# A selective-scan block with a spiking layer behind it: softplus in one ScalarE pass, a state moved between engines, layer norm's root on ScalarE, and no engine loop

**Profiler page.** One profiled execution on the slowest core, in us unless ns is written; L12 is line 12 of the kernel. 1 busy time (PEld: TensorE's weight loads), 2 busy tenths in 40 slices (PEclk: granted clock), 3 DMA queues, 4 the chain that ended last, 5 costly groups with the idle time before them and its releaser, 6 DMA issues.

```text
span 4503.0 us, 74479 instructions
## 1 busy us (share of the span) xinstructions
PE 3586.6 (80%) x20244; PEld 2240.9 (50%) x20244; DVE 4078.2 (91%) x4065; ACT 3334.3 (74%) x5686; POOL 4010.6 (89%) x2661
## 2 busy tenths in 40 slices
PE   6788888787887888877878778877878878888876
PEld 3445445554454555555545555545555545445544
DVE  2999999999999999999999999998999999999996
ACT  3777787777777777777777777777777777777774
POOL 3999999889998899988999889998899888999994
PEclk8899999999999989998999989998899998999988
DMA  4223223232233223322232223322232223312310
GB/s 124 69 83 94 79 60 99 85 94 64 78 92 96 78 60 98 91 80 74 76 95 83 78 71 97 87 74 74 71 100 84 74 74 92 98 60 68 109 53 21
DMA packets 189416, 364.40 MB, mean 81 GB/s; under 512 B 27416, under 2 KB 164120, under 8 KB 188960
## 3 DMA queue, kind: packets, MB, share of 16 engines
q1 hardware_dynamic: 188960, 359.12, 27.2%
HBM read 289.84 MB, written 69.21 MB: 80 GB/s over the span
## 4 chain that ended last, share of the span: by engine, by line
POOL 34%; issue 26%; PE 15%; DVE 15%; ACT 7%; DVEq 1%; POOLq 1%; DMA 0%; ACTq 0%; SPq 0%
POOL st L599 28%; DVE st L1054 11%; PE ht L1196 6%; DVE y L1030 2%; POOL y L632 2%; PE work L1267 2%; ACT decay L741 2%; PE work L1233 2%; PE work L1238 1%; PE work L1228 1%; POOL xb L641 1%; POOL st L606 1%; PE work L1274 1%; ACT L931 1%; PE work L1169 1%
## 5 line engine op out<-in xcount | busy, mean ns | idle before, releaser
L1054 DVE TENSOR_TENSOR_SCAN st<-decay,st 128x1024 f32<-128x1024 f32 (+1 forms) x1536 | 2730.3, 1778 | 168.3 <-ACT decay L741 74.8
L599 POOL TENSOR_TENSOR st<-xc,bbc 128x1536 f32<-128x1536 f32 x768 | 2653.5, 3455 | 22.9 <-DMA bbc<-brow 11.0
L741 ACT ACTIVATE decay<-dt,neg_a 128x1024 f32<-128x1024 f32 (+1 forms) x1536 | 1362.0, 900 | 506.8 <-DVE st L1054 504.1
L1196 PE MATMUL ht<-ident,st 128*128 128x128 f32 x9216 | 1372.5, 300 | 444.1 <-DVE st L1054 369.0
L1196 PEld LDWEIGHTS ht<-ident,st 128*128 128x128 f32 x9216 | 1146.4, 154 | 767.9 <-issue 431.9
L1030 DVE SCALAR_TENSOR_TENSOR y<-ht,ct,y 128x512 f32<-128x512 f32 x1536 | 1119.2, 729 | 92.2 <-PE ht L1196 92.0
L632 POOL TENSOR_TENSOR y<-y,weighed 128x512 f32<-128x512 f32 x624 | 794.2, 1273 | 206.5 <-ACT weighed L770 204.0
L770 ACT ACTIVATE weighed<-ht,ct 128x512 f32<-128x512 f32 x624 | 427.0, 684 | 291.2 <-PE ht L1196 289.5
L1169 PE MATMUL work<-tri,conv_w 96*32 96x384 f32 x4608 | 434.8, 512 | 19.1 <-ACT xc L726 13.1
L1233 PE MATMUL work<-xn,win 128*128 128x384 f32 x768 | 343.7, 592 | 130.5 <-DVE volt L1010 100.3
L1228 PE MATMUL work<-xn,win 128*128 128x480 f32 x768 | 355.9, 588 | 4.6 <-ACT xn L873 3.2
(11 more groups left out here) (111 smaller groups left out, 3519.7 us busy)
## 6 DMA issues: line engine op xcount, KB each, us to landing
bbc<-brow SPq DMA_DIRECT2D x192, 768.0 KB, 6.1
tri<-rows_of_xh SPq DMA_DIRECT2D x576, 200.0 KB, 3.9
rows_of_xh<-xhp SPq DMA_DIRECT2D x192, 250.0 KB, 2.6
out_dram<-ot SPq DMA_DIRECT2D x43, 384.0 KB, 4.3
xin<-in_x_dram SPq DMA_DIRECT2D x42, 384.0 KB, 3.3
st<-in_x_dram SPq DMA_DIRECT2D x6, 384.0 KB, 5.9
out_dram<-y SPq DMA_DIRECT2D x4, 384.0 KB, 2.5
brow<-xp SPq DMA_DIRECT2D x48, 24.0 KB, 1.5
```

The lines of the kernel that those rows point to most:

```text
L599: u = g.tensor_tensor(slot, xc[:, kq % 2, :, :], bbc[:, piece_slot(kq, p), n % PIECE, :].unsqueeze(1).to_broadcast([P, DC, T]), ALU.mult)
L741: a.activation(flat(decay[:, :, :])[:, lo:hi], flat(dt[:, (k + ahead) % 2, :, :])[:, lo:hi], ACT.Exp, scale=neg_a[:, n:n + 1]).then_inc(s_ ...
L1054: v.tensor_tensor_scan(state[:, lo:hi], flat(decay[:, :, :])[:, lo:hi], state[:, lo:hi], 0.0 if h == 0 else state[:, lo - 1:lo], ALU.mult, ...
L1196: last = t.transpose(ht[:, m, c * P:(c + 1) * P], st[:, j, c, m * P:(m + 1) * P], ident[:, :])
```

**Old kernel.**

- time, median of 3: 4500.74 us (4500.32 to 4503.28)
- profiled execution: 4504.98 us, span 4503.0 us
- VectorE busy: 4078.2 us (91%)
- GpSimd busy: 4010.6 us (89%)
- TensorE matmul busy: 3586.6 us (80%)
- ScalarE busy: 3334.3 us (74%)
- chain that ended last: GpSimd 34%, issue 26%, TensorE 15%, VectorE 15%, ScalarE 7%
- scans L1054: 2730.3 us, 1536 of them
- GpSimd's scan inputs L599: 2653.5 us, 768 of them
- mean granted clock of TensorE: 0.917

**Reference program.**

```python
xh, z = split(x @ W_in)                       # B=8, 48x48, 256 -> 2 x 512
xc = depthwise_conv3x3(xh)
dt_r, Bp, Cp = split(xc @ W_xproj)            # rank 8, 16 states, 16 states
dt_seq = jax.nn.softplus(dt_r @ W_dt + b_dt)  # [B, 2304, 512]
A = -jnp.exp(A_log)                           # 16 values
dtN = dt_seq @ W_dtN + b_dtN
def step(h, t):                               # over the 2304 positions
    dA = jnp.exp(dt_t[:, :, None] * A)
    h = dA * h + (dtN_t * B_t)[:, None, :] * x_t[:, :, None]
    y = jnp.einsum('bdn,bn->bd', h, C_t) + Dskip * x_t
mu = y.mean(-1); var = ((y - mu) ** 2).mean(-1)
y = ((y - mu) / jnp.sqrt(var + LN_EPS) * ln_g + ln_b) * silu(z)
x = x + y @ W_out + b_out
x = x + lif(_gn(x) @ W.T + b)                 # over the 8 images:
#   v += (h - v) / 2;  spike = v >= 1;  v = 0 where it spiked
```

**Modification.**

- `dt`: two ScalarE passes for each quarter from PSUM (Relu into `xb`, Abs into `dt`), an Exp and a Ln over the whole block in step 9, and GpSimd's addition over the whole block are replaced by one Softplus pass from PSUM for each quarter. The quarters stay where they were, two in step 7 and two in step 8, and at the end of either step the tables of Exp and Ln are loaded again.
- `OWN` loses state 8: its third tile is weighed by ScalarE and added by GpSimd.
- Layer norm: the mean is negated and the inverse root found on ScalarE (Copy, then Ln and Exp with scale -0.5) in place of GpSimd's four small operations, of which the last stays.
- A slot of the spiking layer that began at step 9 took steps 9 and 10; now both halves are charged and fired in step 9, and the second is reset in step 10.
- The engine loop over images 1 to 6 is written out.

The diff, with some lines of context cut:

```diff
@@ -42,6 +42,7 @@
...
 L1_AT = {kc: k for k, taken in L1_SLOTS.items() for kc, _ in taken}
+BOTH_AT = 9
 TO_STEP = {1: 4, 9: 13}
...
@@ -53,7 +54,7 @@
...
 NTD = NT - 1
-OWN = (8, 10, 11,)
+OWN = (10, 11,)
 NWT = NS - len(OWN)
...
@@ -78,12 +79,16 @@
...
 
+def l1_step(a, h):
+
+    return a if a == BOTH_AT else a + h
+
+
 def groups(k, s):
...
     for kc, a in L1_SLOTS.get(k, ()):
-        if s in (a, a + 1):
-            dve.append((L1, f"l{kc}_{s - a}"))
+        dve += [(L1, f"l{kc}_{h}") for h in range(CH) if s == l1_step(a, h)]
         if s == TO_STEP[a]:
...
@@ -236,6 +241,7 @@
...
         ln_rs = sb("ln_rs", [P, NT])
+        eps = sb("eps", [P, 1])
         ln_nb = sb("ln_nb", [P, NT])
...
@@ -273,9 +279,6 @@
...
         s_put = [sem(f"xh{c}_written") for c in range(DC)]
-        s_exp = sem("dt_exp")
-        s_ln = sem("dt_log")
-        s_dt = sem("dt_ready")
         s_brow = sem("b_rows_written")
...
@@ -367,13 +370,9 @@
...
                 iteration(-1, k)
-            for k in range(K):
-                iteration(0, k)
-            with eng.Fori(1, B - 1, 1) as b:
+            for b in range(B):
                 for k in range(K):
                     iteration(b, k)
-            for k in range(K):
-                iteration(B - 1, k)
             for k in range(2):
...
@@ -530,6 +529,7 @@
...
             g.memset(far[:, :], FAR)
+            g.memset(eps[:, :], LN_EPS)
             g.memset(units[:, 0:1], 0.5)
...
@@ -661,23 +661,9 @@
...
                         accumulate_last(b, k, NS - Y_LAG + s, 1)
-                    if s == Y_LAG and POST in do:
-                        pool.wait_ge(s_y, (q0 + 1) * NS * NTD)
-                        pool.wait_ge(s_lnact, q0 * 2 + 1)
-                        hold("pool", pool, b)
-                        g.tensor_scalar(ln_nm[:, :], ln_sum[:, :], -1.0 / D, 0.0, ALU.mult, ALU.add).then_inc(s_lnp, 1)
                     if s == Y_LAG + 1 and POST in do:
-                        pool.wait_ge(s_lnact, q0 * 2 + 2)
-                        hold("pool", pool, b)
-                        g.tensor_scalar(ln_ve[:, :], ln_ss[:, :], 1.0 / D, LN_EPS, ALU.mult, ALU.add).then_inc(s_lnp, 1)
-                        pool.wait_ge(s_lnp, q0 * 4 + 2)
-                        g.tensor_tensor(ln_rs[:, :], ln_ve[:, :], half_neg[:, 0:NT], ALU.pow).then_inc(s_lnp, 1)
-                        pool.wait_ge(s_lnp, q0 * 4 + 3)
+                        pool.wait_ge(s_lnact, q0 * 5 + 5)
                         g.tensor_tensor(ln_nb[:, :], ln_nm[:, :], ln_rs[:, :], ALU.mult).then_inc(s_lnp, 1)
-                    if s == 9 and PRE in do:
-                        pool.wait_ge(s_ln, b * K + k + 2)
-                        p1 = (k + 1) % 2
-                        g.tensor_tensor(dt[:, p1, :, :], xb[:, :, :], dt[:, p1, :, :], ALU.add).then_inc(s_dt, 1)
                     if s == 11 and POST in do:
...
@@ -743,7 +729,7 @@
...
 
-                    act.wait_ge(s_dt, q1 + 1)
+                    await_emptied(act, b, k, f"dt{DC - 1}")
                     await_filled(act, b, k, "dn")
...
@@ -773,20 +759,14 @@
...
                     e = b * (K - 1) + k
-                    act.wait_ge(s_dt, q1 + 1)
+                    await_emptied(act, b, k, f"dt{DC - 1}")
                     need(act, s_cs, e * 2)
+                    hold("act", act, b)
                     if isinstance(b, int) and b <= 0:
...
                     last.then_inc(s_a0, 1)
-
-                def exp_and_log():
-
-                    await_emptied(act, b, k, f"dt{DC - 1}")
-                    a.activation(dt[:, p1, :, :], dt[:, p1, :, :], ACT.Exp, scale=-1.0).then_inc(s_exp, 1)
-                    act.wait_ge(s_exp, q1 + 1)
-                    a.activation(dt[:, p1, :, :], dt[:, p1, :, :], ACT.Ln, bias=1.0).then_inc(s_ln, 1)
 
...
@@ -816,8 +796,7 @@
...
                         i = await_filled(act, b, k, name)
-                        a.activation(xb[:, c, :], work[:, i, 0:T], ACT.Relu, bias=bdt[:, c:c + 1])
-                        a.activation(dt[:, p1, c, :], work[:, i, 0:T], ACT.Abs,
+                        a.activation(dt[:, p1, c, :], work[:, i, 0:T], ACT.Softplus,
                                      bias=bdt[:, c:c + 1]).then_inc(emptied[i], 1)
...
@@ -832,8 +811,6 @@
...
                         c = int(name[1:])
-                        if c == 0 and pre:
-                            act.wait_ge(s_dt, q1 + 1)
                         bank_copy(name, zs[:, c, :], T, func=ACT.Silu)
...
@@ -888,17 +865,28 @@
...
                                      accum_out=ln_sum[:, NTD:NT]).then_inc(s_lnact, 1)
+                        act.wait_ge(s_lnact, q0 * 5 + 1)
+                        act.wait_ge(s_y, (q0 + 1) * NS * NTD)
+                        need(act, s_lnp, q0)
+                        hold("act", act, b)
+                        a.activation(ln_nm[:, :], ln_sum[:, :], ACT.Copy, scale=-1.0 / D).then_inc(s_lnact, 1)
                     if s == Y_LAG + 1 and post:
 
-                        act.wait_ge(s_lnp, q0 * 4 + 1)
+                        act.wait_ge(s_lnact, q0 * 5 + 2)
                         hold("act", act, b)
...
                         last.then_inc(s_lnact, 1)
+                        act.wait_ge(s_lnact, q0 * 5 + 3)
+                        hold("act", act, b)
+                        a.activation(ln_ve[:, :], ln_ss[:, :], ACT.Ln, scale=1.0 / D, bias=eps[:, :]).then_inc(s_lnact, 1)
+                        act.wait_ge(s_lnact, q0 * 5 + 4)
+                        hold("act", act, b)
+                        a.activation(ln_rs[:, :], ln_ve[:, :], ACT.Exp, scale=-0.5).then_inc(s_lnact, 1)
                     if s == Y_LAG + 2 and post:
 
-                        act.wait_ge(s_lnp, q0 * 4 + 4)
+                        act.wait_ge(s_lnp, q0 + 1)
                         hold("act", act, b)
...
@@ -906,8 +894,6 @@
...
                             evacuate(name, kind)
-                    if s == 9 and pre:
-                        exp_and_log()
                     if s == 12 and pre and k < K - 1:
...
@@ -922,12 +908,13 @@
...
                     for kc, a0_step in (L1_SLOTS.get(k, ()) if L1 in do else ()):
-                        if s in (a0_step, a0_step + 1):
-                            copy_membrane(kc, s - a0_step)
+                        for h in range(CH):
+                            if s == l1_step(a0_step, h):
+                                copy_membrane(kc, h)
                     for kind, name in late:
...
                             evacuate(name, kind)
-                    if s in (10, 11) and post:
+                    if s in (7, 8) and pre or s in (10, 11) and post:
                         a.preload_act_table_set(TABLES)
...
@@ -1025,7 +1012,7 @@
...
                 if n == NS - 1:
-                    need(dve, s_lnp, q * 4 - 3)
+                    need(dve, s_lnact, q * 5 - 3)
                     total = ln_sum[:, m:m + 1]
...
@@ -1069,7 +1056,11 @@
...
                             for kc, a in L1_SLOTS.get(k, ()):
-                                if s in (a, a + 1):
+                                if a == BOTH_AT and s == a + 1:
+                                    reset(b, k, kc, 1)
+                                if a == BOTH_AT and s == a:
+                                    charge_and_fire(b, k, kc, 0)
+                                if a != BOTH_AT and s in (a, a + 1):
                                     charge_and_fire(b, k, kc, s - a)
...
@@ -1097,7 +1088,10 @@
...
                         for kc, a in L1_SLOTS.get(k, ()):
-                            if s in (a, a + 1):
+                            if a == BOTH_AT and s == a:
+                                reset(b, k, kc, 0)
+                                charge_and_fire(b, k, kc, 1)
+                            if a != BOTH_AT and s in (a, a + 1):
                                 reset(b, k, kc, s - a)
...
@@ -1249,7 +1243,8 @@
...
                         elif name == "dn":
-                            pe.wait_ge(s_dt, q1 + 1)
+                            await_emptied(pe, b, k, f"dt{DC - 1}")
+                            hold("pe", pe, b)
                             for c in range(DC):
...
```

**Outcome.** The edit saved 1.8% of the run time.

The kernel with the change takes 4418.68 us (4413.75 to 4424.94) against 4500.53 us; the ratio is 0.9818, 95% interval 0.9801 to 0.9835. That is 82 us or 1.8% less.

A forecast was written before the change was run, and what follows sets the result against it. VectorE and GpSimd were taken as both nearly full, the kernel ending where either is held up. Per block 1.2 + 1.0 + 0.5 us saved, 1.2 given back: 72 us over 48 blocks, plus 8 for the loop; 4420 us, 4330 to 4505.

The forecast's parts named there:

- dt's: dt's path in each block: saves 1.2 and 1.0 us by GpSimd's dropped addition, gives back 1.2 us on ScalarE; 48 us in all.
- the loop's: Engine loop over images 1 to 6 written out: no profile row for it, counted as 8 us saved.
- The first term: State 11: VectorE's wait of 1.22 us for GpSimd, which had added up dt, should go in each block.
- The second term: GpSimd behind dt's dropped addition: it keeps about 1 us of lead in each block for the gates that follow.
- The third term: ScalarE up to state 10's decay: table loads give back 1.2 us a block; the 0.83 us wait stays or grows to 2 us.
- The estimate: ScalarE, steps 7 and 8: four passes of 0.58 us become two passes and two table loads of 1.28 us, 1.4 us more.
- Layer norm: Layer norm's root, 0.86 us, leaves GpSimd; with a wait for ScalarE counted, 0.5 us saved in each block.
- The expected wait: Layer norm: GpSimd waits for two more small ScalarE passes, so 0.5 us is counted of the root's 0.86 us.
- The way to slower: Both decays 1.4 us late without slack, GpSimd's gain lost in waits for ScalarE: 1.3 us a block lost, 4563 us; slower 0.13.

**Why the prediction was right in sum and wrong in two of its terms.**

- **The sum.** Forecast were 80 us of gain and a time of 4420 us; measured were 82 us and 4418.68 us. Two terms of the sum missed in opposite directions, dt's by about 20 us and the loop's by about 28 us, so that the sum is better than its parts, and that it came within 2 us is luck.
- **The main cause.** No single part made the gain. Starting from the kernel before, writing the loop out alone took the ratio to 0.9921 (36 us); layer norm's root on ScalarE in addition to 0.9882 (18 us); softplus in one pass, state 8 on the other engines and the new spiking slots in addition to 0.9818 (29 us). Behind these stand VectorE's shorter gaps: 19.6 us at the loop's turns, 0.4 us a block from state 3 to 4 beside layer norm, and 0.5 us a block from state 8 to 12, where 32 us of waits for GpSimd went, 31 us of waits for ScalarE came, and VectorE has 28 us less to do (busy 4075.4 us with the three parts undone, 4047.4 with them).
- **The loop: the term that was too small.** It had been put at 8 us for want of a row. The row was in the trace: at the turn of the loop, from image 3 to image 4, VectorE stood 3.67 us though the scan's input and its decay had been written, and scan followed scan after 9.64 us in place of 5.77 us. The five turns are 19.6 us. An earlier first scan (87.0 us in place of 93.6) and some 3.5 us in each image of the loop make up the rest; in the traces the three come to 47 us, in the times to 36. Their cause was not tried, and the first scan came at 82.0 to 89.5 us in the other kernels without the loop, so its share is uncertain. The Trainium skill ("Runtime: NRT & Kernel Launch", "Instruction fetch mechanics") states that a taken branch whose target is outside the present window of instructions forces a fetch before the engine goes on; the idle time at the turn agrees with that, but no run here separates a fetch from the rest of what the turn does.
- **dt: the right mechanism, the wrong size.** It was forecast that GpSimd's addition over dt would stop delaying state 11, that GpSimd would keep a lead of about 1 us, and that table loads would give back 1.2 us on ScalarE: 1.0 us net, 48 us in all. With dt's path, state 8 and the slots undone together the kernel lost 29 us, 0.6 us a block. The first term had been read in one block and counted in all 48: the wait of 1.22 us stands at that size in block 0 of each image alone, and the trace without the three has 32 us of waits for GpSimd at state 11 in all, 0.7 us a block. They did vanish, and VectorE's waits for GpSimd before its scans fell from 58 us (38.5 and 19.6) to 25 us (14.9 and 9.7). The second term, the lead of 1 us, is not to be seen: behind state 12, up to the next block's state 0, it took 22.53 us without the three and takes 22.75 us with them. The third term was too large as a mean and too small in the block that it was read from: VectorE's waits for decays at states 9 and 10 grew by 31 us, 0.65 us a block, but in block 0 one wait of 0.83 us became two, of 1.14 and 1.34 us, and the distance from state 8 to state 12 shrank only from 22.25 to 22.02 us.
- **Why the loads cost more in block 0.** The estimate took four old passes of 0.58 us at 2.3 us. In the trace they follow each other after 0.46 us. ScalarE was away from the scan's decays for 1.75 us of a step before (end of the carry 2301.27, weighing 2303.02) and is away 3.67 us now (2247.65 to 2251.32), 1.9 us more and not 1.4. The two rows of the kernel before, then those of the new kernel, in time:

```profile
2301.07 0.20 ACT L758 ACTIVATE carry<-st 128x4 f32<-128x4 f32 x1
...
2303.02 0.70 ACT L770 ACTIVATE weighed<-ht,ct 128x512 f32<-128x512 f32 x1
```

```profile
2247.45 0.20 ACT L744 ACTIVATE carry<-st 128x4 f32<-128x4 f32 x1
2247.67 1.28 ACT L799 ACT_TABLE_LOAD   x1
2248.96 1.05 ACT L799 ACTIVATE dt<-work,bdt 128x384 f32<-128x384 f32 x2
...
2250.03 1.28 ACT L918 ACT_TABLE_LOAD   x1
...
2251.32 0.69 ACT L756 ACTIVATE weighed<-ht,ct 128x512 f32<-128x512 f32 x1
2251.91 1.72 ACT L727 ACTIVATE decay<-dt,neg_a 128x1024 f32<-128x1024 f32 x2
...
2253.05 2.29 DVE L1041 TENSOR_TENSOR_SCAN st<-decay,st 128x1024 f32<-128x1024 f32 x1 [1.14 <-ACT decay L727]
```

  With Relu in Softplus's place and no loads (dt is then not softplus) the step from state 8 to 9 took 4.67 us in place of 5.89, nothing waited, and the kernel took 4310.6 us: the four loads of 1.283 us in a block are 5.1 us of ScalarE, of which 2.3 us came through to the end, by late decays and also by late transposes of the state (63 us and 38 us of VectorE's waits, near zero without the loads). The Trainium skill ("ScalarE: Activation LUTs", "What ACT_TABLE_LOAD costs") states 1283 ns for a load, which the trace has to the nanosecond, and some 1380 ns of draining with it, 2.66 us a switch; here the weighing starts 0.01 us after the second load ends, so only the first figure is seen.
- **Layer norm: the size right, the steps to it not all.** 24 us were forecast, 0.5 us a block, from GpSimd's root of 0.86 us less a wait for ScalarE. Undone in the new kernel it cost 28 us, done beside the old dt path it gave 18 us; in the traces the step that it shortens in every kernel, from state 3 to 4, gives 17 us, and much of the rest goes with TensorE's clock between states 4 and 5. The expected wait did not come: GpSimd waited 3.9 us for the root in all, since ScalarE had it ready before GpSimd's third-tile addition was over. And GpSimd was relieved of 1.3 us a block, not 0.86 (its busy time is 3905.3 us with the root and 3843.1 without), since two smaller operations went with the root. Less than half of that reached the end.
- **The way to slower** (every delay of a decay counts in full and GpSimd's gain is lost) held for the first half only: the waits for decays did grow, but GpSimd's gain was kept.
- **State 8 and the slots.** Undone alone they gave ratios of 0.9839 and 0.9831 against 0.9818, within each other's intervals; how the 29 us divide among dt, state 8 and the slots stays open.
- **The clock, of which the forecast said nothing.** In blocks 2 to 4 of images 1 to 7, 21 blocks, the step from state 4 to 5 takes 5.2 us at a granted clock of 1.00 of TensorE and 5.9 to 7.0 us where it stands at 0.50 for some 3.4 us. In the profiled executions the slow form stood in 6 blocks of the new kernel, 11 of the kernel before, 12 with dt's path, state 8 and the slots undone, 14 with the norm's root back on GpSimd, and 18 with state 8 alone back on VectorE. At about 1.3 us each this is some 6 us of the whole gain and 16 us where state 8 was put back, more than that kernel lost. Differences of 5 to 10 us between these kernels can therefore not be put down to the work that was moved, and why the clock falls stays open.

**What to carry to other kernels.**

Where two engines are filled almost to the same share and a third serves both, cost a move of work by the length of the gap that it opens between two services of the third engine, from the end of one row to the start of the next, and not by adding up mean durations, which overlap. A wait read in one block is worth its sum over all blocks: 1.22 us in one of them was 0.7 us in the mean. A function that replaces four operations is not cheap if it changes the table twice between two instructions that others wait for: here that exchange gave 29 us with its side changes, and its loads alone hold 108 us. And look at one turn of every engine loop in the trace, on each engine, before the loop's price is guessed.

**What the runs showed of the hardware that was not expected.**

- The turn of an engine loop cost 3.5 to 4.3 us from scan to scan, although the input and the decay of VectorE's next scan lay ready; and steps with spiking work took 6.7 to 6.8 us inside the loop and 6.4 us in the image written out behind it.
- The same step, with the same instructions, took 5.2 us at a granted clock of 1.00 and 6.7 us where TensorE had 0.50 for half of it, and from kernel to kernel the slow form stood in 6 to 21 of 21 blocks.
- Softplus, Relu and Abs over 128x384 from PSUM took 576, 567 and 579 ns: the price of Softplus lay in its table loads alone. The Trainium skill ("ScalarE: Activation LUTs", "What ACT_TABLE_LOAD costs") has all functions at the same rate, and the trace agrees within 12 ns.
